# An early-fusion embedding kernel: quantised values rounded by the write to fp16, and the output split between three engines

### What is the reference?

```python
def fq_act_asym(x):                       # 8 bits, one scale for the whole tensor
    xmin, xmax = minimum(x.min(), 0), maximum(x.max(), 0)
    scale = maximum((xmax - xmin) / 255, EPS)
    zp = round(-xmin / scale)
    return (clip(round(x / scale) + zp, 0, 255) - zp) * scale
def fq_act_sym(x):                        # one scale for the whole tensor
    scale = maximum(abs(x).max() / 127, EPS)
    return clip(round(x / scale), -128, 127) * scale
def fq_weight(w):                         # one scale for each row
    scale = maximum(abs(w).max(axis=1, keepdims=True) / 127, EPS)
    return clip(round(w / scale), -128, 127) * scale
# ln(x) is scaled for each channel by a power of two, and w1's columns by the same;
# xq = fq_act_asym(...); h = gelu(xq @ fq_weight(w1).T + b1)
# y = fq_act_sym(h) @ fq_weight(w2).T + b2;  out = h1 + fq_act_asym(y)
```

### Which lines change?

Every quantised operand of a product is now written once, as fp16. Scales are multiplied by UNIT = 2^24, so the product value/scale comes out as the wanted integer times 2^-24; fp16's steps are 2^-24 there, so the write rounds it. No second pass follows. The zero point cancels in x and y and leaves only a cap (`min`). Then: w1's rows are reduced from a product with the channel scales, spread by a matmul, and w1^T, loaded as such, is rounded in place of the transposition; w1 is made positive in four pieces during attention; x is quantised by GpSimd, all but one half piece; maxima are spread over the partitions by one matmul against a broadcast column; the hidden maxima are taken in 9 instructions in place of 14; the chunks of h are divided anew between the engines; the last bias steps go partly to VectorE; of the output VectorE makes ten tiles alone, and six tiles are rounded and restored by ScalarE and added to h1 by GpSimd. The counts of warming matmuls in WARM_F go from (13, 16, 1) to (10, 9, 1).

```diff
-STORES = [(0, 2), (2, 5), (5, 8), (8, 11), (11, 14), (14, 16)]
-SCALAR_OUTPUT = [("shift", 0), ("shift", 1), ("shift", 2), ("round", 4), ("shift", 3), ("round", 5), ("shift", 4), ("shift", 5)]
+BY_VECTOR_ALONE = [(0, 2), (2, 5), (5, 8), (8, 10)]
+BY_SCALAR_AND_POOL = [(10, 12), (12, 14), (14, 16)]
-WARM_F = (13, 16, 1)
+WARM_F = (10, 9, 1)
-ROUND_H = [(0, 3, 3), (0, 3, 3), (0, 2, 4), (3, 0, 3), (3, 0, 3)]
+ROUND_H = [(0, 3, 3), (0, 3, 3), (0, 3, 3), (2, 0, 4), (3, 0, 3)]
+UNIT = 2.0 ** 24
...
 # GpSimd
-            for n in (0, 1, 3):
-                for c in range(2):
-                    pool.tensor_scalar(xu[:, n, c, ...], xt[:, c, piece(n)], xsc[:, c:c + 1], xs[0:HALF, 3:4], ALU.mult, ALU.add)
+            for n in range(NPIECE):
+                for c in range(2 if n else 1):
+                    pool.tensor_scalar(xq[:, c, piece(n)], xt[:, c, piece(n)], xsc[:, c:c + 1], xs[0:HALF, 3:4], ALU.mult, ALU.min)
...
-                for k in range(ROUND_H[m][0]):
-                    pool.tensor_scalar(rounded_h(hh, m)[:, k, :], hidden[:, k, slice(*CUTS[m])], hs[:, 4:5], HALFMAGIC, ALU.mult, ALU.add)
-                for k in range(ROUND_H[m][0]):
-                    pool.tensor_scalar(hq[:, k, slice(*CUTS[m])], rounded_h(hh, m)[:, k, :], 1.0, -HALFMAGIC, ALU.mult, ALU.add)
+                for k in range(FK)[chunks_of(m, 0)]:
+                    pool.tensor_scalar(hq[:, k, slice(*CUTS[m])], hidden[:, k, slice(*CUTS[m])], hs[:, 4:5], 0.0, ALU.mult, ALU.add)
+            for g, (first, last) in enumerate(BY_SCALAR_AND_POOL):
+                pool.tensor_tensor(res[:, first:last, :], yd[:, first:last, :], h1[:, first:last, :], ALU.add)
...
 # TensorE
-            pe.transpose(PS[0:2, 1, 0:HALF], top[:, :], ident[0:HALF, 0:HALF])
-            pe.matmul(PS[:, 2, 0:3], ones[0:2, :], dg[:, 0, 1:4], start=True, stop=True)
-            for c in range(2):
-                for k in range(FK):
-                    mm = pe.transpose(PS[0:HALF, 6 + c, :].bitcast(BF16)[:, 128 * k:128 * (k + 1)], w1q[:, k, HALF * c:HALF * (c + 1)], ident_b[:, :])
+            for n in range(2):
+                mm = pe.matmul(PS[:, 7, HALF * n:HALF * (n + 1)], top[:, n:n + 1].to_broadcast([HALF, 128]), ident[0:HALF, 0:HALF], start=True, stop=True)
+            for k in range(FK):
+                pe.matmul(to, w1inv[:, k:k + 1].to_broadcast([128, HALF]), ident[:, :], start=True, stop=True)
...
-            pe.transpose(PS[0:1, 0, 0:128], hs[:, 0:1], ident[:, :])
-            pe.matmul(PS[:, 1, 0:1], ones[0:1, :], hs[0:1, 1:2], start=True, stop=True)
+            pe.matmul(PS[:, 0, 0:128], hs[:, 0:1].to_broadcast([128, 128]), ident[:, :], start=True, stop=True)
...
 # ScalarE
-                act.activation(rounded_h(hh, m)[:, chunks, :], hidden[:, chunks, slice(*CUTS[m])], ACT.Copy, scale=hs[:, 4:5], bias=HALFMAGIC)
-                if m >= BY_VECTOR:
-                    act.activation(hq[:, chunks, slice(*CUTS[m])], rounded_h(hh, m)[:, chunks, :], ACT.Copy, bias=-HALFMAGIC)
+                act.activation(hq[:, chunks, slice(*CUTS[m])], hidden[:, chunks, slice(*CUTS[m])], ACT.Copy, scale=hs[:, 4:5])
+            def round_y(g):
+                act.activation(yu[:, tiles, :], y[:, tiles, :], ACT.Identity, scale=ysc[:, 8:9], bias=ysc[:, 9:10])
+            def restore_y(g):
+                act.activation(yd[:, tiles, :], yu[:, tiles, :], ACT.Identity, scale=ysc[:, 11:12], bias=ysc[:, 10:11])
...
 # VectorE
+                if 6 <= i < 10:
+                    part = w1_sb[:, FK * EMB // 4 * (i - 6):FK * EMB // 4 * (i - 5)]
+                    dve.scalar_tensor_tensor(out=part, in0=part, scalar=-1.0, in1=part, op0=ALU.mult, op1=ALU.max)
...
-            dve.tensor_tensor(w1s[:, 0:4, :], w1_v[:, 0:4, :], PS[:, 0, 0:EMB]..., ALU.mult)
-            dve.tensor_reduce(w1scale[:, 0:4], w1s[:, 0:4, :], AX.X, ALU.max, apply_absolute_value=True)
+                    dve.tensor_tensor_reduce(w1s[:, k, :], w1_v[:, k, :], PS[:, 5, 0:EMB], 1.0, 0.0, ALU.mult, ALU.max, w1scale[:, k:k + 1])
...
+                for c in range(2):
+                    dve.scalar_tensor_tensor(out=w1qt[:, c, cols], in0=w1t_sb[:, c, cols], scalar=small[:, 5, c:c + 1], in1=rows, op0=ALU.mult, op1=ALU.mult)
...
-                    dve.tensor_scalar(rounded_h(hh, m)[:, k, :], hidden[:, k, slice(*CUTS[m])], hs[:, 4:5], HALFMAGIC, ALU.mult, ALU.add)
-                dve.tensor_scalar(hq[:, :, slice(*CUTS[m])], rounded_h(hh, m), HALFMAGIC, None, ALU.subtract)
+                    dve.tensor_scalar(hq[:, chunks, slice(*CUTS[m])], hidden[:, chunks, slice(*CUTS[m])], hs[:, 4:5], None, ALU.mult)
...
             def round_y(g):
-                dve.tensor_scalar(yu[:, tiles, :], y[:, tiles, :], yinv, yzero, ALU.mult, ALU.add)
+                dve.tensor_scalar(yr[:, tiles, :], y[:, tiles, :], yinv, ycap, ALU.mult, ALU.min)
```

More of the change, by code:

```diff
@@ L122, in key_start @@
     return min(max(sub_start(b) - WIN // 2, 0), T - KT_W)
-UNITS = [(k, 2 * PIECE * half, min(2 * PIECE * (half + 1), TOKENS)) for half in range(2) for k in range(FK)]
-UNITS[-1:] = [(FK - 1, 2 * PIECE, 3 * PIECE), (FK - 1, 3 * PIECE, TOKENS)]
-UNITS[0:1] = [(0, 0, PIECE), (0, PIECE, 2 * PIECE)]
+UNITS = ([(k, PIECE * n, PIECE * (n + 1)) for n in range(2) for k in range(2)] + [(k, 0, 2 * PIECE) for k in range(2, FK)]
+         + [(k, 2 * PIECE, TOKENS) for k in range(FK - 1)] + [(FK - 1, 2 * PIECE, 3 * PIECE), (FK - 1, 3 * PIECE, TOKENS)])
+MAXIMA = [(0, 2), (2, 4), (4, 6), (6, 8), (8, 10), (10, 12), (12, 13), (13, 14), (14, 15)]
 EXTREMA = [(2 * n, 2 * n + 2) for n in range(QTILES // 2 - 1)] + [(QTILES - 2, QTILES - 1), (QTILES - 1, QTILES)]
@@ L322, in build @@
         setup = sem("setup")
[L323 removed]
+        u_ready, p_divided, norm_step, xln_ready, x_by_pool, b2_step = (sem(n) for n in ("u_ready", "p_divided", "norm_step", "xln_ready", "x_by_pool", "b2_step"))
         comb_ready, embed_ready, lnt_ready, g_ready, table_ready, spread_ready = (
@@ L549, in _ @@
[L549 to L555, removed]
-                for k in range(ROUND_H[m][0]):
-                    pool.tensor_scalar(rounded_h(hh, m)[:, k, :], hidden[:, k, slice(*CUTS[m])], hs[:, 4:5], HALFMAGIC, ALU.mult, ALU.add).then_inc(hh_by_pool, 1)
-                for k in range(ROUND_H[m][0]):
-                    pool.wait_ge(hh_by_pool, sum(part[0] for part in ROUND_H[0:m]) + k + 1)
-                    pool.tensor_scalar(hq[:, k, slice(*CUTS[m])], rounded_h(hh, m)[:, k, :], 1.0, -HALFMAGIC, ALU.mult, ALU.add).then_inc(hq_by_pool, 1)
+                if i >= 2 and i % 2 == 0 and i <= SHORT_NORM:
+                    normalise_tile(i - 1)
@@ new lines, in _ @@
+            pool.tensor_scalar(b2_split[64:128, :], b2_rest[64:128, 0, :], 1.0, 0.0, ALU.mult, ALU.add).then_inc(b2_step, 1)
+            pool.wait_ge(b2_rest_done, 2)
+            pool.tensor_scalar(b2_split[96:128, :], b2_rest[96:128, 1, :], 1.0, 0.0, ALU.mult, ALU.add).then_inc(b2_step, 1)
+            pool.wait_ge(b2_step, 3)
+            for m in range(len(CUTS)):
+                for k in range(FK)[chunks_of(m, 0)]:
+                    pool.tensor_scalar(hq[:, k, slice(*CUTS[m])], hidden[:, k, slice(*CUTS[m])], hs[:, 4:5], 0.0, ALU.mult, ALU.add).then_inc(hq_by_pool, 1)
@@ L562, in _ @@
+            pool.wait_ge(yconst_done, 2)
+            pool.wait_ge(yscale_step, 5)
+            pool.tensor_scalar(ysc[:, 10:11], ysc[:, 9:10], ysc[:, 0:1], -1.0 / UNIT, ALU.mult, ALU.mult).then_inc(yback_done, 1)
+            for g, (first, last) in enumerate(BY_SCALAR_AND_POOL):
+                pool.wait_ge(y_by_scalar, g + 1)
+                pool.tensor_tensor(res[:, first:last, :], yd[:, first:last, :], h1[:, first:last, :], ALU.add).then_inc(res_by_pool, 1)
         @block.sync
@@ L583, in _ @@
             sp.dma_start(w1_sb[:, :], w1).then_inc(ld_w1, 16)
-            for g, (first, last) in enumerate(STORES):
-                sp.wait_ge(res_done, g + 1)
+            for engine, g in STORES:
+                if engine == "vector":
+                    first, last = BY_VECTOR_ALONE[g]
+                    sp.wait_ge(res_done, g + 1)
+                else:
+                    first, last = BY_SCALAR_AND_POOL[g]
+                    sp.wait_ge(res_by_pool, g + 1)
                 tiles = min(last, QTILES - 1) - first
@@ new lines, in _ @@
+            for c in range(2):
+                mm = pe.matmul(PS[:, 5, HALF * c:HALF * (c + 1)], small[:, 5, c:c + 1].to_broadcast([HALF, 128]), ident[0:HALF, 0:HALF], start=True, stop=True)
+            mm.then_inc(csrow_ready, 1)
+            pe.wait_ge(scale_step, 4)
+            pe.wait_ge(xt_saved, 2 * QTILES)
+            for n in range(2):
+                mm = pe.matmul(PS[:, 7, HALF * n:HALF * (n + 1)], top[:, n:n + 1].to_broadcast([HALF, 128]), ident[0:HALF, 0:HALF], start=True, stop=True)
@@ L815, in _ @@
+            mm.then_inc(xrange_ready, 1)
+            keep_clock(6, WARM_F[1])
+            pe.wait_ge(w1inv_step, 2)
+            for k in range(FK):
```

(166 more changed lines are left out.)

183 lines of the change are left out of this document (52 added, 131 removed).

### Where does the old version spend its time?

The page is one execution under the profiler, slowest core; times in us unless marked ns, Lnnn a source line. Parts: engine busy times, 40 slices in busy tenths (PEclk is TensorE's granted clock), DMA queues, the critical chain, the costliest instruction groups (busy, mean ns, idle before and its releaser), DMA issues.

```text
span 154.2 us, 3602 instructions
## 1 busy us (share of the span) xinstructions
PE 127.0 (82%) x1242; PEld 95.3 (62%) x1242; DVE 121.7 (79%) x452; ACT 92.6 (60%) x253; POOL 66.4 (43%) x111
## 2 busy tenths in 40 slices
PE   7779997799997999989997799797898987786100
PEld 7768983346956765657775688595442965775000
DVE  3039899986678999878886869799699979968793
ACT  3001411774548999979999355527799658910290
POOL 5003471300002559999999742099300046880000
PEclk9999999999999999999999789959999999999755
DMA  4899992000000000000000000000000000000047
GB/s 143 288 354 371 238 284 84 0 0 0 4 0 0 6 0 6 0 4 2 9 0 4 0 0 4 2 0 0 0 0 0 4 0 0 0 4 0 0 136 266
DMA packets 4469, 8.54 MB, mean 55 GB/s; under 512 B 507, under 2 KB 2651, under 8 KB 4452
## 3 DMA queue, kind: packets, MB, share of 16 engines
q1 hardware_dynamic: 4308, 7.73, 15.9%
q10 hardware_dynamic: 144, 0.59, 1.1%
HBM read 6.77 MB, written 1.55 MB: 54 GB/s over the span
## 4 chain that ended last, share of the span: by engine, by line
DVE 32%; PE 25%; POOL 23%; ACT 6%; issue 5%; DMA 5%; DVEq 1%; SPq 1%; POOLq 0%; ACTq 0%
DVE hmaxs L1292 8%; POOL arena_b L481 8%; POOL xln L486 6%; PE PS L614 5%; DMA arena_a<-in_patches 5%; PE PS L706 3%; POOL arena_g L557 3%; PE PS L699 3%; POOL rstd L494 2%; PE PS L694 2%; POOL arena_b L560 2%; DVE arena_g L1310 2%; PE PS L763 2%; ACT arena_f L1005 2%; DVE xmins L1190 2%
## 5 line engine op out<-in xcount | busy, mean ns | idle before, releaser
L600 PE MATMUL PS<-ones 128*128 128x128 f32 x174 | 26.0, 308 | 1.7 <-POOL spread L439 1.1
L481 POOL TENSOR_TENSOR arena_b<-arena_b,rden 128x512 f32<-128x512 f32 x16 | 16.7, 1041 | 23.7 <-DVE rden L1144 23.7
L925 ACT ACTIVATE arena_b<-arena_a,negmax 128x128 f32<-128x128 f32 x64 | 24.9, 395 | 1.2 <-DVE negmax L1132 1.2
L600 PEld LDWEIGHTS PS<-ones 128*128 128x128 f32 x174 | 23.9, 218 | 2.8 <-POOL spread L439 1.1
L1132 DVE CUSTOM_DVE_ANT_0 arena_a<-PS,arena_g 128x128 f32<-128x128 f32 x64 | 14.8, 286 | 4.3 <-PE PS L736 3.6
L614 PE MATMUL PS<-wp_sb,arena_a 128*128 128x192 f32 (+1 forms) x84 | 15.1, 330 | 1.7 <-DMA arena_a<-in_patches 1.7
L1292 DVE TENSOR_REDUCE hmaxs<-arena_a 128x1 f32<-128x1024 f32 (+3 forms) x14 | 13.7, 1044 | 1.4 <-ACT arena_a L988 1.4
L889 ACT ACTIVATE std<-mv,eps_ln 128x1 f32<-128x1 f32 (+2 forms) x8 | 2.4, 294 | 20.6 <-DVE mv L1016 20.6
L614 PEld LDWEIGHTS PS<-wp_sb,arena_a 128*128 128x128 f32 (+1 forms) x84 | 12.6, 177 | 3.1 <-DMA arena_a<-in_patches 1.1
L988 ACT ACTIVATE arena_a<-PS,w_sb,gscale 128x1024 f32<-128x1024 f32 (+3 forms) x14 | 13.8, 1090 | 1.3 <-PE PS L830 1.2
L925 ACT ACTIVATION_READ_ACCUMULATOR arena_b<-arena_a,negmax 128x1 f32 x64 | 12.5, 195 | 0.0
(11 more groups left out here) (228 smaller groups left out, 286.5 us busy)
## 6 DMA issues: line engine op xcount, KB each, us to landing
arena_a<-in_patches SPq DMA_DIRECT2D x6, 384.0 KB, 8.3
out<-arena_c SPq DMA_DIRECT2D x4, 288.0 KB, 2.2
w_sb<-in_w SPq DMA_DIRECT2D x1, 579.0 KB, 17.1
wp_sb<-in_wp ACTq DMA_DIRECT2D x1, 576.0 KB, 5.0
arena_f<-in_w SPq DMA_DIRECT2D x1, 576.0 KB, 13.5
arena_f<-in_w1t SPq DMA_DIRECT2D x1, 576.0 KB, 15.4
hid_sb<-in_hid SPq DMA_DIRECT2D x1, 545.5 KB, 9.5
arena_b<-in_ids SPq DMA_DIRECT2D x1, 385.0 KB, 12.0
```

The source lines that it names most:

```text
L481: pool.tensor_tensor(prob[:, i % 3, :, :], prob[:, i % 3, :, :], rden[:, i % 2, :].rearrange("p (n a) -> p n a", a=1).to_broadcast([128, 4 ...
L600: pe.matmul(PS[:, bank, 0:128], ones[:, :], ones[:, :], start=True, stop=True)
L925: act.activation(prob[:, i % 3, n, :], biased[:, i % 2, n, :], ACT.Exp, bias=negmax[:, i % 2, n:n + 1], scale=-1.0, accum_out=sums[:, i % ...
```

### How fast was the old version?

| | us |
|---|---|
| median of 3 executions | 158.0 (156.47 to 158.15) |
| the profiled execution, its time | 156.07 |
| its span in the trace | 154.2 |
| busy in the span: TensorE, VectorE, ScalarE, GpSimd | 127.0, 121.7, 92.6, 66.4 |
| mean granted clock of TensorE | 0.947 |

### What was predicted before the run?

The prediction took latency, a sequence of chains with global maxima between, as the bound, not TensorE throughput. Its terms, 4.8 + 0.5 + 4.6 + 0.4 + 0.9 - 0.8 = 10.4 us off 158.0, gave 147.6 us, between 144.5 and 150.6.

### Faster or slower?

Run time went down by 2.9%.

| | before | after |
|---|---|---|
| median | 157.7 us (156.47 to 158.15, 4 runs) | 152.95 us (152.92 to 152.99, 4 runs) |
| ratio | | 0.9711, 95% interval 0.9653 to 0.9769 |
| the profiled execution: its time, its span | 156.07, 154.2 | 152.92, 151.1 |
| busy: TensorE, VectorE, ScalarE, GpSimd | 127.0, 121.7, 92.6, 66.4 | 121.4, 117.4, 86.2, 70.7 |

Faster by 2.9%; the forecast was 147.6 us within 144.5 to 150.6. In the span of the kernel after, in 40 slices of 3.78 us, the 28th to 30th (from 102 to 113.4 us) hold the start of the first layer: GpSimd is full there and VectorE falls to 7, 4 and 3 tenths.

The account below looks back on a forecast made before the run.

Parts of the forecast that it names:

- First stage, from x's extrema to the first layer: First reduction over x's maxima to the first layer's first matmul: about 7.3 us in place of 12.1, 4.8 less.
- The GELU pass keeps its work: 0 gained: First layer with its GELU and maxima, up to the reciprocal of h's scale: work unchanged, 0 us gained.
- Spreading h's maximum with one matmul: Before h's scale: one matmul instead of two spreads the maximum over the partitions, 0.5 us less.
- y's scale: 0.4 less: Step between the y extrema and the output, 2.5 us before the change: 0.4 us less.
- Quantising h and taking y: From h's scale to the y extrema: VectorE becomes the limit, 13 us in place of 17.7, 4.6 less.
- Output: 0.9 less than 6.1: Last stage: VectorE's share about 4.7 us, ScalarE and GpSimd end near 5.2, 0.9 less than 6.1.
- Attention: 0.8 more: Four absolute-value operations over w1 on VectorE inside attention: about 1.4 us added, of which perhaps 0.8 shows.
- The other side, TensorE at half clock: Fewer warming matmuls leave both layers at half clock, about 6 us each, ending near 159.5; held unlikely.

### Why the forecast of 147.6 us was too low by 5.4

The main cause is GpSimd's quantising of x. The changed kernel does it in seven instructions that multiply and take a minimum, and one of 512 columns takes 2.10 us; with multiply and add in place of that (the cap of x left out), the same source, the same fp16 destination and the same sizes, it takes 0.725 us and the kernel takes 148.93 us instead of 152.95. So 4.0 us were lost there, nearly as much as the whole change brought (157.7 to 152.95).

By stages of the two profiled executions the forecast was missed by +4.6 us from the first GELU to h's scale, +1.4 before it, +0.5 in the second layer, +0.2 in y's scale, +1.3 in the output, +0.5 after it and -1.3 in attention, together 7.3 unrounded; the medians moved 1.6 us more than the two executions, and the forecast started from 158.0 and not 157.7, which leaves 5.4.

**First stage, from x's extrema to the first layer: forecast 7.3 us, 4.8 less.** The new length was right: from 95.83 the first matmul came at 102.96, 7.1 us later. The old length, 12.1 us, was misread. The forecast took 108.39, the row of the first layer in the chain of waits, for the first matmul; the timeline has two matmuls at 106.86 and the first GELU at 107.55. The chain shows the step that ended last, and the first pair wasn't on it; the six matmuls at 108.39 were, which had waited 0.94 us for a later piece of x. Counted to the first GELU the stage fell from 11.2 to 7.8 us: 3.4 less, so 1.4 of the forecast 4.8 never were there. With multiply and add in GpSimd the stretch from the first GELU to h's scale takes 17.5 us, as before the change (17.7), and the kernel is still 1.3 us above the forecast: these 1.4 us and the output, set against what attention gave, are what is left.

**"The GELU pass keeps its work: 0 gained", from the first layer's start to the maxima of h.** This is the step that failed. The work stayed (ScalarE 13.8 us before, 14.3 after), but its supply didn't. The forecast added up VectorE's instructions and gave GpSimd's new ones on x no duration, which would do only if they were about as quick as the old multiply and add to uint8 (0.795 us for 512 columns). They took 14.4 us in a row; TensorE waited 2.47 and 1.41 us for pieces, ScalarE 3.9 us for products after its first GELU, and from the first GELU to h's scale went 21.8 us in place of 17.7. With the minimum kept and a constant as its operand, one instruction took 2.04 us and the kernel 153.34: the operation costs it, not the operand. The profile of the kernel before had a sign that GpSimd's time goes by the operations: its subtract-and-multiply took 1.008 us for 192 columns (128 partitions, float32 written), its multiply-and-add 0.795 us for 512 (96 partitions, uint8 written).

**Spreading h's maximum with one matmul: 0.5 less.** The steps from the last reduction to the reciprocal's end fell from 1.73 to 1.48 us, 0.25 less. **y's scale: 0.4 less.** It fell from 2.40 to 2.24 us, 0.16 less.

**Quantising h and taking y: 13 us instead of 17.7.** It took 13.69 (17.81 before), 4.1 less. Right in mechanism: the forecast made VectorE the limit with 3.9 + 8.8 us of work, and VectorE was busy for 12.35 of the 13.69 us; ScalarE ended its share in 6.5 us (6.7 forecast), GpSimd its five instructions in 3.3 us (about 5 forecast). The forecast had no term for what VectorE waits. The bias of the second layer is split in three between GpSimd and VectorE, TensorE stood for 1.20 us before the first bias matmul, 3.5 us after h's scale, and VectorE then waited 0.8 us in all for TensorE's products; that these waits are the 0.7 us more is read from the trace, and no run took them out (timeline of the kernel after):

```profile
127.98 0.91 POOL L519 TENSOR_SCALAR b_split<-b_rest 32x192 bf16<-32x192 f32 x1 [0.53 <-DVE b_rest L1280]
...
128.95 0.34 PE L815 MATMUL PS<-b_split,part_sel 128*128 128x384 bf16 x1 [1.20 <-POOL b_split L519]
```

**Output: 0.9 less than 6.1.** It took 6.56 us, 0.44 more. The forecast expected VectorE's share to take 4.7 us, and ScalarE with GpSimd to end at 5.2. (It counted 14 tiles that VectorE rounds in the kernel before; there are 11, as ScalarE rounds two groups, five tiles.) VectorE's share alone is 4.38 us when GpSimd's additions are left out, and the kernel then takes 151.02 us, 1.93 less than with them. With them, VectorE's combination of 576 columns took 1.55 us in place of 0.81, and its rounding of 384 columns 1.15 in place of 0.47: they start while an addition runs and end after it. What failed here is that the forecast let the two engines run side by side, each at its own speed. The Trainium skill's page "SBUF — State Buffer", section "Who interferes with whom", has a rule for this: a VectorE instruction with two SBUF inputs and a GpSimd instruction that reads SBUF go one after the other over shared ports. By it the combination that started 0.20 us into a 1.14 us addition would lose 0.94 us, an estimate by that page's rule; it lost 0.74, so the trace agrees in kind and is 0.20 us short of it. The rounding, with one SBUF input, was held up as well. The transfers after the last computation took 0.5 us more (3.15 against 2.63), which the forecast had at 0 and no run took apart.

**Attention: 0.8 more.** The four instructions that make w1 positive cost nothing there that the end shows: the reduction of x's extrema began at 95.83 against 96.33, although VectorE was busy about 2 us more up to there (75.3 us against 73.3). Where the 1.3 us against the forecast come from no run shows; the granted clock up to there was 1.00 against 0.98.

**The other side, TensorE at half clock, ending near 159.5:** not in both layers. The mean granted clock was 0.957 against 0.947. But for some 4 us of the first layer TensorE did fall to the lower of its two levels (1.2 in place of 2.4 GHz): after it had stood for 2.47 us waiting for GpSimd, the granted clock was 0.66, 0.50, 0.50 and 0.64 in the four microseconds from 107 to 111, and 22 matmuls took 6.59 us where the next 22, at 1.00, took 4.75. With multiply and add, and the same fewer warming matmuls, it was 1.00 throughout that layer (103 to 121 us), so the wait for GpSimd and not the smaller count brought it. How much of the 4.0 us went that way no run shows.

With both GpSimd costs gone, the kernel takes 147.19 us against a forecast of 147.6. The two are not the same work, as the kernel so measured leaves out x's cap and the additions of h1. And that they meet is partly luck: attention gave 1.3 us more than forecast and the medians moved 1.6 us more than the two profiled spans, while the first stage gave 1.4 less. What makes the kernel before vary between 155.44 and 158.51 us stays open.

### What carries over to other kernels?

When a pass moves to GpSimd or changes its operations there, look for a row of that very pair of operations, not of that size (multiply and add took 0.725 us where multiply and minimum took 2.04), and write down when each of its pieces is ready for the engine behind it. Take the start of a stage from the timeline, since the chain of waits leaves out instructions that were not last. Count what GpSimd's additions cost a VectorE that works beside them and ends last: with the three of 1.14 us left out, the kernel took 1.93 us less. Whether another engine could make them for less was not tried.

### What did the runs show of the hardware?

GpSimd's `tensor_scalar` depends on the pair of operations. Per column, from float32 to fp16 on 96 partitions: multiply and add 1.4 ns (725 ns for 512), multiply and minimum 4.0 to 4.1 ns (2040 and 2099 for 512). Subtract and multiply took 5.5 ns (1061 for 192), but with float32 written, on 128 partitions and with both operands read for each partition, so that the operations make this difference is not shown. The Trainium skill's page "GPSIMD Engine Reference", section "Elementwise — side-by-side cycle accounting", gives 769 ns as measured for 512 elements, its best case, a tight loop; the trace agrees roughly for multiply and add, which took 725 ns, 6% less, while multiply and minimum took more than 2.6 times as long.

Writing fp16 in steps of 2^-24, below its smallest normal value, cost no engine anything that the rows show: ScalarE took 1.48 us for 1440 columns, as it had for ordinary fp16 values in the kernel before, GpSimd 0.67 us for 480 columns in both kernels, and the fp16 matmuls of the second layer 246 ns each, as the bf16 ones had.
